# A transformer decoder block on one core: the exponentials of self-attention transposed by VectorE in 32x32 blocks, and the product with v on sixteen 32x32 array tiles

**Profiler page.** The page is one execution under the profiler, slowest core; times in us unless marked ns, Lnnn a source line. Parts: engine busy times, 40 slices in busy tenths (PEclk is TensorE's granted clock), DMA queues, the critical chain, the costliest instruction groups (busy, mean ns, idle before and its releaser), DMA issues.

```text
span 299.8 us, 9750 instructions
## 1 busy us (share of the span) xinstructions
PE 283.1 (94%) x3458; PEld 228.7 (76%) x3470; DVE 224.0 (75%) x423; ACT 237.7 (79%) x641; POOL 173.0 (58%) x368
## 2 busy tenths in 40 slices
PE   7897999999999999999999999999999999999664
PEld 6465777787888887779798888788878877788443
DVE  1149758585765655999948888898687979999994
ACT  0669988977289578999998769997888798698682
POOL 8234058154746691387745584526538878767861
PEclk9999999999999999999999999999999999999999
DMA  7999100000000000000000000000000000010012
GB/s 212 343 366 357 57 1 3 2 0 2 3 3 3 2 2 2 1 2 2 1 21 20 3 2 20 2 4 2 17 3 3 8 12 2 2 38 20 20 52 70
DMA packets 12103, 12.67 MB, mean 42 GB/s; under 512 B 1685, under 2 KB 11289, under 8 KB 12057
## 3 DMA queue, kind: packets, MB, share of 16 engines
q1 hardware_dynamic: 10648, 11.40, 11.6%
q10 hardware_dynamic: 1408, 0.67, 0.8%
HBM read 9.96 MB, written 2.10 MB: 40 GB/s over the span
## 4 chain that ended last, share of the span: by engine, by line
PE 71%; POOL 9%; DVE 7%; issue 6%; DMA 3%; ACT 2%; SPq 1%; DVEq 0%; POOLq 0%; ACTq 0%
PE bank L1947 8%; PE bank L2141 8%; PE bank L2150 7%; PE bank L2029 7%; PE quad L2114 5%; PE bank L2132 5%; PE quad L2008 4%; PE bank L1953 4%; PE quad L2091 3%; PE bank L2041 3%; PE bank L2170 3%; DMA xres<-in_x 3%; PE bank L2189 2%; PE bank L1941 2%; PE bank L1980 2%
## 5 line engine op out<-in xcount | busy, mean ns | idle before, releaser
L964 ACT ACTIVATE c_p<-quad 77x512 f32<-77x512 f32 x64 | 33.8, 596 | 7.3 <-PE quad L2118 7.3
L927 ACT ACTIVATE a_p<-bank 128x512 f32<-128x512 f32 x48 | 27.2, 608 | 7.7 <-PE bank L2029 7.4
L918 ACT ACTIVATE a_sB<-quad,a_nmB 128x256 f32<-128x256 f32 x64 | 29.8, 491 | 4.2 <-DVE a_nmB L1454 4.1
L2141 PE MATMUL bank<-c_y,xw_s 128*128 128x128 f32 x256 | 32.0, 278 | 0.4 <-DVE c_y L1520 0.4
L2141 PEld LDWEIGHTS bank<-c_y,xw_s 128*128 128x128 f32 x256 | 30.1, 192 | 1.4 <-issue 1.0
L2150 PE MATMUL bank<-xw_s,c_h 128*128 128x256 f32 x128 | 30.8, 383 | 0.0
L1501 DVE TENSOR_REDUCE c_nm<-quad 128x16 f32<-128x1232 f32 x16 | 23.0, 1436 | 7.6 <-PE quad L2091 7.3
L2150 PEld LDWEIGHTS bank<-xw_s,c_h 128*128 128x128 f32 x128 | 23.2, 190 | 3.1 <-ACT c_h L973 0.2
L1604 DVE SCALAR_TENSOR_TENSOR f_h<-bank,f_s,fb_s 128x512 f32<-128x512 f32 x28 | 20.4, 743 | 6.9 <-PE bank L2170 4.1
L918 ACT ACTIVATE a_sA<-a_mA,a_nmA 128x128 f32<-128x128 f32 x64 | 25.2, 411 | 0.0
L973 ACT ACTIVATE c_h<-bank,xb_s 128x128 f32<-128x128 f32 x64 | 18.3, 374 | 7.1 <-PE bank L2141 7.1
(11 more groups left out here) (167 smaller groups left out, 778.1 us busy)
## 6 DMA issues: line engine op xcount, KB each, us to landing
out<-f_o SPq DMA_DIRECT2D x16, 128.0 KB, 1.7
xres<-in_x SPq DMA_DIRECT2D x1, 1536.0 KB, 10.0
c_p<-in_wqT SPq DMA_DIRECT2D x2, 512.0 KB, 7.0
c_p<-in_wo SPq DMA_DIRECT2D x1, 1024.0 KB, 9.7
f_h<-in_fw1T SPq DMA_DIRECT2D x1, 1024.0 KB, 12.2
fw_t<-in_fw2T SPq DMA_DIRECT2D x1, 1024.0 KB, 11.2
xw_s<-in_xw SPq DMA_DIRECT2D x2, 512.0 KB, 9.4
fb_s<-in_fb SPq DMA_DIRECT2D x1, 512.0 KB, 6.4
```

Source lines behind the costliest of these rows:

```text
L918: nc.scalar.activation(s[:, r, c, :], scores, ACT.Exp, bias=nm[:, r, c:c + 1], accum_out=a_sum[:, qt, c, r:r + 1]).then_inc(sa.sem["act"], 1)
L927: nc.scalar.activation(dst, src, ACT.Copy).then_inc(sa.sem["act"], 1)
L964: nc.scalar.activation(c_p[0:M, :, qt * P:(qt + 1) * P].rearrange("p (c j g) t -> p c j g t", c=KC, g=Q2)[:, :, j, :, :], quad[0:M, j, :]. ...
L2141: last = mm(bank("xm", f"w1{t}", i)[:, m * P:(m + 1) * P], xw1_s[:, c, m * P:(m + 1) * P], c_y[:, t, c, :], start=c == 0, stop=c == KC - 1)
```

**Old kernel.**

| | before |
|---|---|
| time, median of 3 | 301.73 us (301.1 to 301.98) |
| span of the profiled execution | 299.8 us |
| TensorE matmuls busy | 283.1 us (94%), 3458 |
| TensorE weight loads busy | 228.7 us (76%), 3470 |
| VectorE busy | 224.0 us (75%) |
| ScalarE busy | 237.7 us (79%) |
| GpSimd busy | 173.0 us (58%) |
| chain that ended last | TensorE 71%, GpSimd 9%, VectorE 7%, issue 6% |
| TensorE, 40 slices | 90% or more busy from slice 5 to slice 37 |
| granted TensorE clock | full in every slice |

**Task.**

```python
def _L0_attn_ref(x, wq, wk_down, wv_down, wk_up, wv_up, wo):
    scale = HEAD_DIM ** (-0.5)
    q = (x @ wq).reshape(Bq, Tq, N_KV, N_REP, HEAD_DIM)
    k_lat = (x @ wk_down).reshape(Bq, Tq, N_KV, D_LAT)
    v_lat = (x @ wv_down).reshape(Bq, Tq, N_KV, D_LAT)
    k = jnp.einsum('bkhl,ld->bkhd', k_lat, wk_up)
    v = jnp.einsum('bkhl,ld->bkhd', v_lat, wv_up)
    scores = jnp.einsum('bqhrd,bkhd->bhrqk', q, k) * scale
    scores = jnp.where(causal, scores, jnp.finfo(scores.dtype).min)
    probs = jax.nn.softmax(scores, axis=-1)
    y = jnp.einsum('bhrqk,bkhd->bqhrd', probs, v)
    y = y.reshape(Bq, Tq, N_HEADS * HEAD_DIM)
    return y @ wo

x = x + _L0_attn_ref(_layernorm(x, axis=-1), ...)
x = x + _L0_xattn_ref(_layernorm(x, axis=-1), ctx_768, ...)
x = x + _L0_ffn_ref(_layernorm(x, axis=-1), ...)
```

**Modification.** The layout of the exponentials becomes one tile `a_s` per batch with, for each head slot, A's 128 keys and B's 256 keys side by side. `sa_tr` and `sa_copy` go; a new VectorE element `sa_T` transposes each 32x32 block of it where it stands, into `a_t`, four instructions a batch, each 128 partitions by 768 elements. A key then sits in the partition of its place within its block of 32, in the quadrant of its query's block. So every quadrant needs all of v: a new SyncE element `sp_v4` stores v to DRAM and loads it back into all four quadrants as `a_v4`. `so_pv` becomes 104 matmuls a batch on 32x32 tiles (row quadrant a = block of 32 queries, column quadrant r = head), 40 of them with 128 columns and 64 with 64, adding up over the key blocks in `quad`. `so_y` is one VectorE instruction a batch instead of two. All queues are put in another order, the arithmetic of the other stages stays.

```diff
+        a_v4 = [sb(f"a_v4{n}", [P, TT * Q4, 2 * L]) for n in range(2)]
-        a_sA = sb("a_sA", [P, 4, KC, P])
-        a_sB = sb("a_sB", [P, 4, KC, T])
+        a_s = sb("a_s", [P, 4, KC, P + T])
-        a_p = sb("a_p", [P, KC, 4, 3, P])
+        a_t = sb("a_t", [P, 4, KC, P + T])
...
 QUAD_EMPTIED = {
     ("sa", "suA"): ("dve", ("mkA",)),
     ("sa", "suB"): ("act", ("exB01", "exB11", "exB21", "exB31")),
+    ("so", "pv"): ("dve", ("y",)),
...
+            def sp_v4(i):
+                sp.wait_ge(*sp_.after("act", "v", i))
+                sp.dma_start(vrows[i].rearrange("(t p) l -> p t l", p=P), a_v[i % 2][:, :, :]).then_inc(st_v, 16)
+                sp.wait_ge(st_v, 16 * (i + 1))
+                sp.wait_ge(*so.after("pe", "pv", i - 2))
+                for a in range(4):
+                    sp.dma_start(a_v4[i % 2][a * L:(a + 1) * L, :, :].rearrange("p (t b) l -> p t b l", t=TT),
+                                 vrows[i].rearrange("(t b p) l -> p t b l", t=TT, b=Q4)).then_inc(ld_v4[i % 2], 16)
...
             def sa_exp(i, u, r):
-                act.wait_ge(*sa.after("pe", f"tr{u}{r // 2 if u == 'A' else r}", i - 1))
+                act.wait_ge(*sa.after("dve", f"T{r}", i - 1))
...
-            def sa_copy(i, u, n):
-                act.wait_ge(*sa.after("pe", f"tr{u}{n}", i))
-                for c in range(KC):
-                    act.wait_ge(*so.after("pe", f"pv{c}", i - 1))
-                dst, src = transposed_scores(i, u, n)
-                nc.scalar.activation(dst, src, ACT.Copy).then_inc(sa.sem["act"], 1)
...
+            def sa_T(i, r):
+                for u in ("A", "B"):
+                    dve.wait_ge(*sa.after("act", f"ex{u}{r}1", i))
+                dve.wait_ge(*so.after("pe", "pv", i - 1))
+                nc.vector.transpose(a_t[:, r, :, :].rearrange("p c k -> p (c k)"), a_s[:, r, :, :].rearrange("p c k -> p (c k)")).then_inc(sa.sem["dve"], 1)
+
+            def so_y(i):
+                dve.wait_ge(*so.after("pe", "pv", i))
                 dve.wait_ge(*so.after("act", "rd", i))
                 dve.wait_ge(*so.after("pe", "wo", i - 1))
-                nc.vector.tensor_tensor(a_y[:, c, :], bank("so", f"pv{c}", i)[:, 0:T], a_rd[:, c, :], op=ALU.mult).then_inc(so.sem["dve"], 1)
+                def by_quadrant(t):
+                    return t[:, :, :].rearrange("p c (t a k) -> p a (c t) k", t=TT, a=Q4)
+
+                nc.vector.tensor_tensor(by_quadrant(a_y), quad[:, :, 0:T // Q4 * KC].rearrange("p a (n k) -> p a n k", k=L), by_quadrant(a_rd),
+                                        op=ALU.mult).then_inc(so.sem["dve"], 1)
...
-            def sa_tr(i, u, n):
-                free("sa", f"tr{u}{n}", i)
-                dst = bank("sa", f"tr{u}{n}", i)
...
-                for b in range(4):
-                    last = nc.tensor.transpose(dst[:, b * P:(b + 1) * P], src[b], ident[:, :])
-                last.then_inc(sa.sem["pe"], 1)
-
-            def so_pv(i, c):
-                free("so", f"pv{c}", i)
...
-                dst, v = bank("so", f"pv{c}", i), a_v[i % 2]
-                for t in range(TT):
-                    for r in range(4):
-                        last = mm(dst[r * L:(r + 1) * L, t * P:T], v[:, t, group(r) * L:(group(r) + 1) * L], a_p[:, c, r, 2 * t:2 + t, :],
-                                  start=t == 0, stop=t == TT - 1)
+            def so_pv(i):
+                if quads.emptied("so", "pv", i):
+                    pe.wait_ge(*quads.emptied("so", "pv", i))
+                pe.wait_ge(ld_v4[i % 2], 64 * (i // 2 + 1))
+                for r in range(4):
+                    pe.wait_ge(*sa.after("dve", f"T{r}", i))
+                for b in range(2 * Q4):
+                    kt, kq = divmod(b, Q4)
+                    for a in range(kq if kt else 0, Q4):
+                        for r in range(4):
+                            rows, cols = slice(a * L, (a + 1) * L), slice(r * L, (r + 1) * L)
+                            v = a_v4[i % 2][rows, b, group(r) * L:(group(r) + 1) * L]
+                            p = a_t[rows, r, :, :].rearrange("p c (t k) -> p c t k", t=3)
+                            y = quad[cols, a, 0:KC * TT * L].rearrange("p (c t k) -> p c t k", c=KC, t=TT)
+                            if kt == 0 and b <= a:
+                                last = mm(y, v, p[:, :, 0:TT, b * L:(b + 1) * L], start=b == 0, stop=False)
+                            else:
+                                last = mm(y[:, :, 1, :], v, p[:, :, 1 + kt, kq * L:(kq + 1) * L], start=False, stop=kt == 1 and kq == a)
                 last.then_inc(so.sem["pe"], 1)
...
             def so_wo(i):
-                for c in range(KC):
-                    pe.wait_ge(*so.after("dve", f"y{c}", i))
+                pe.wait_ge(*so.after("dve", "y", i))
```

The queues of batch 1 show how the order changes around it (TensorE, before and after):

```diff
-        sa.suA.1 sp.k.2 sa.trB1.0 sa.trA0.0 sa.trB2.0 sa.suB.1 so.rd.0 pro.v6.0 so.pv1.0 so.pv0.0 sp.q.2 pro.v3.0
-        so.wo.0 sa.trB3.1 pro.v4.0 sa.suA.2 sa.trA0.1 sa.trB2.1 sp.xT.3 sa.trB1.1 sa.trA1.1 sa.suB.2 sa.trB0.1
+        sa.suB.0 sp.q.1 pro.k1.0 sp.k.1 pro.k3.0 pro.wvo.0 sa.suA.1 sa.suB.1 sp.xT.2 so.rd.0 sp.k.2 sp.v.1 sp.q.2
+        sp.xT.3 so.pv.0 pro.v4.0 sa.suA.2 so.wo.0 sp.k.3 sa.suB.2 sp.v.2 sp.q.3 sp.xT.4 pro.v0.0 xp.xT.0 pro.v7.0
```

More of the change, by code:

```diff
@@ L442, in decoder_kernel @@
         ld_sh = sem("ld_sh")
+        ld_v4 = [sem(f"ld_v4{n}") for n in range(2)]
+        st_v = sem("st_v")
         ld_q = [sem(f"ld_q{c}") for c in range(KC)]
@@ L474, in decoder_kernel @@
         KH = B * M // 2
[L476 to L481 removed]
         def group(r):
             return head_at(0, r) // 4
+        vrows = [nc.dram_tensor(f"vrows{i}", (T, 2 * L), F32).ap() for i in range(B)]
         block = ctx.enter_context(nc.Block())
@@ L1059, in _ @@
             sp_v(0)
+            sp_xT(1)
             f2_pre(0)
+            sa_exp(0, "A", 2)
+            sa_exp(0, "A", 0)
+            sa_exp(0, "A", 1)
+            sp_q(1)
+            sa_exp(0, "B", 0)
+            sa_exp(0, "B", 1)
+            sa_exp(0, "B", 2)
+            sa_exp(0, "B", 3)
+            sp_k(1)
+            sa_exp(0, "A", 3)
+            pro_k(3)
             pro_wvo()
-            sp_xT(1)
             pro_k(1)
-            sa_exp(0, "A", 2)
-            sa_exp(0, "A", 1)
@@ L1101, in _ @@
+            sp_xT(2)
+            so_rd(0)
+            sa_exp(1, "A", 0)
+            f2_pre(1)
+            sa_exp(1, "B", 0)
+            sa_exp(1, "B", 2)
+            sa_exp(1, "B", 1)
+            sa_exp(1, "B", 3)
+            sp_k(2)
+            sp_q(2)
+            sp_v(1)
+            sp_xT(3)
+            sa_exp(1, "A", 2)
+            sa_exp(1, "A", 3)
+            sp_v(2)
+            sp_k(3)
+            sp_q(3)
+            sa_exp(2, "B", 2)
+            sp_xT(4)
             xp_xT(0)
-            so_rd(1)
@@ L1166, in _ @@
+            xs_exp(1, 1, 2)
             f1_qT(0, 1)
-            xm_relu(1, 0)
-            sa_copy(3, "B", 2)
-            xs_mT(2, 0)
-            so_rd(3)
-            sa_copy(3, "A", 0)
-            sp_q(5)
+            f1_pre(0)
+            f1_gelu(0, 0)
+            so_rd(3)
+            f1_pre(1)
+            f2_ssq(0, 0)
+            xs_mT(2, 1)
+            f1_gelu(0, 1)
+            f2_pre(2)
+            sa_exp(4, "B", 3)
+            sa_exp(4, "B", 1)
+            sa_exp(4, "B", 2)
@@ L1173, in _ @@
+            sa_exp(4, "B", 0)
+            sp_xT(6)
+            xm_relu(1, 1)
+            sa_exp(4, "A", 1)
+            xm_relu(1, 0)
+            sa_exp(4, "A", 2)
             xs_exp(2, 0, 2)
-            xs_mT(2, 1)
+            sa_exp(4, "A", 0)
+            xs_exp(2, 0, 1)
+            xs_exp(2, 0, 0)
             xs_exp(2, 0, 3)
-            xs_exp(2, 0, 0)
-            xs_exp(2, 0, 1)
-            xm_relu(1, 1)
-            f1_qT(0, 0)
+            f2_pre(3)
+            sa_exp(4, "A", 3)
@@ L1227, in _ @@
+            sa_exp(5, "B", 2)
+            sa_exp(5, "B", 0)
+            xm_relu(2, 0)
+            xp_q(3)
+            so_rd(4)
+            sa_exp(5, "A", 0)
+            sa_exp(5, "A", 2)
+            f2_hT(0, 1)
+            sp_v(6)
+            sa_exp(5, "A", 1)
+            f1_qT(1, 1)
+            xm_relu(2, 1)
+            xs_mT(3, 0)
+            f1_qT(1, 0)
+            sp_xT(7)
+            xs_exp(3, 0, 1)
             xp_xT(4)
-            xm_relu(2, 1)
+            xs_exp(3, 0, 3)
@@ L1677, in _ @@
+            sa_inv(0, "B")
+            sp_ln(3)
+            sa_mask(1, "A")
+            sa_max(1, "A")
+            sa_inv(0, "A")
+            sa_max(1, "B")
+            sa_T(0, 3)
+            pro_abs()
+            so_y(0)
+            sp_ln(4)
+            sa_inv(1, "B")
             pro_v(4)
             sa_mask(2, "A")
-            sa_inv(1, "A")
-            sp_ln(4)
-            sa_inv(1, "B")
-            sa_max(2, "B")
+            so_resid(0)
+            xp_ln(0)
+            sa_T(1, 2)
@@ L1705, in _ @@
             xs_max(1, 1)
             xo_T(0, 1)
+            xp_ln(2)
             sa_max(3, "B")
```

(242 more changed lines are left out.)

1454 lines of the change are left out of this document (589 added, 865 removed).

**Predicted.** The prediction took TensorE to bound the kernel: 283.1 - 40.5 + 28 = 271 us busy, plus 16.7 us idle, made 288 us. Launch difference and better packing left it at 288 us, range 279 to 301.

**Effect.** Change in run time: +7.3%.

| | before | after |
|---|---|---|
| time, median | 301.5 us | 323.85 us |
| ratio, 95% interval | | 1.0725 (1.0682 to 1.0769) |
| span of the profiled execution | 299.8 us | 320.6 us |
| TensorE matmuls busy | 283.1 us | 286.6 us |
| TensorE not busy (span less busy) | 16.7 us | 34.0 us |

The account below looks back on a forecast made before the run.

Parts of the forecast that it names:

- What bounds the kernel: Whole kernel: TensorE bounds it, busy for 283.1 of 299.8 us, with its gaps at the two ends.
- What goes from TensorE: Self-attention on TensorE: 192 transposes of exponentials, 28.3 us, and the old product with v, 12.2 us, go: 40.5 us.
- The price of a small matmul: Self-attention's new product: 832 matmuls on 32x32 tiles, limited by issue, at a cautious 34 ns each: 28 us.
- TensorE's idle time as it was, and the full clock: Final sum: TensorE's present idle time of 16.7 us was added unchanged to 271 us of work, with no clock loss counted.
- VectorE's load: VectorE: 32 transposes of about 1.0 us add 32 us, ending near 255 us, almost as tight as TensorE.
- The strongest other side: Small matmuls cost 55 ns or more, 46 us in all; VectorE work and quad turns add waits: 306 us; slower 0.15.

**Why the prediction was wrong.**

**What bounds the kernel: half right.** It was read from TensorE's 94% busy time that TensorE bounds the kernel, and concluded that each microsecond taken from it shortens the span. Adding works nearly so: 12 wide matmuls a batch, which raised TensorE's busy time by 24 us, made the kernel 20.6 us longer. Taking away does not: with three of four TensorE transposes left out of the kernel before, 14.4 us of TensorE's time, it took 297.31 instead of 301.8 us, a gain of 4.5. Of the rest some 5 us went to the half clock and 2.7 to waits. In the chain of work that ended last TensorE's share fell from 71% to 63%, while VectorE's rose from 7 to 11% and ScalarE's from 2 to 9%.

**What goes from TensorE: the term was too large.** 40.5 us were taken off, the groups' busy times. The groups overlap their neighbours, and what they really added to TensorE's busy time was 34.4 us.

**The price of a small matmul: a wrong unit, nearly cancelled.** 34 ns was the pace of a record of cross-attention's packed product, and was charged to each of 832 matmuls. A float32 matmul here is two records, so the same row says 67 ns a matmul. What the new product took is 13.5 ns a record and 27 ns a matmul, and it added 22.3 us to TensorE's busy time, instead of the 28 forecast. The Trainium skill, "TensorE: Matmul & The Clock Gate", Wait — 56ns, not 53.3ns?, puts the smallest distance between the starts of two matmuls at about 25 ns; the records of this product, on sixteen tiles, start 13 ns apart (208 in 2.7 us), so here the measurement decides.

With both terms right TensorE's busy time would have been 271 us, as forecast; that the two errors cancel is luck. The changed kernel's is 286.6 us.

**The step that failed: TensorE's idle time as it was, and the full clock.** The sum added the old idle time of 16.7 us to the new work, at the clock of the kernel before. The changed kernel's TensorE is not busy for 34.0 us, and 25 us of its matmuls ran at 1.2 instead of 2.4 GHz, which costs 12.5 us of busy time. The Trainium skill, same page, HAM oscillation — how this bites in real kernels, counts the loss as half of the time at the low clock; that agrees with eight records of the output projection, most of which lie in such a stretch: 3.41 us there and 1.89 us at the full clock. By the forecast's way of adding up, with the terms put right, the span would be 271 + 16.7 = 287.7 us; it is 320.6. Two causes make these 32.9 us.

**The main cause of the kernel's being slower: a long burst of small matmuls costs twice its busy time, because TensorE runs out of instructions.** Added alone to the kernel before, a burst of 104 small matmuls a batch cost 45.1 us for 22.8 us of busy time, while wide matmuls with the same busy time, added at the same place, cost 20.6 us. The difference of 24.5 us is in the main stops that no other engine explains (13.0 us) and matmuls at the half clock behind them (20 us, half of that lost). In the changed kernel the dose shows the same: with 56 of the 104 matmuls it took 299.95 us, with all 323.85, so that 10.4 us of product cost 23.9 us; from 16 to 56 matmuls 8.0 us of product had cost 4.1 us. In the changed kernel five such stops took 8.3 us, and the half clock behind four of them cost 6.8 more.

The stops are waits for instructions. TensorE's instructions come in blocks of 256, by transfers of 16 KB. All eight stops of the kernel before with bursts added lie exactly where one block ends and the next begins, the five of the changed kernel within the few records that are missing in its trace, and TensorE resumes 1.2 to 1.7 us after the transfer of a block has ended. In front of these stops, once the inputs were loaded, a block took 3.3 to 3.65 us with the stop in it, while the product goes through 256 instructions in 1.7 us. The fastest block of the kernel before took 4.9 us, so that it never ran out. With the product cut into three parts with other work between them the blocks took 3.2 to 3.7 us, the stops stayed, smaller, and the kernel took 328.09 us.

What makes the clock fall is open in part: it fell behind four of the five stops and not behind the fifth, and in other runs behind stops of 0.85 to 1.5 us that were not a product's. The wide matmuls differ from the small ones in the size of the tiles as well as in the number of instructions; many short instructions on large tiles were not tried.

**The second cause, and the larger part of the miss: the relief had little to give.** With the product nearly left out (16 of 104 matmuls) the changed kernel still took 295.87 us, 5.7 less than before, although TensorE had lost 31 us of work. Added up as in the forecast its span would be 269 us; it is 292.5, so that some 23 of the 32.9 us are there without a long burst: 12.9 us more of waits, nearly all in the middle of the span, and the rest half clock and matmuls that overlap their neighbours less. The rest of the product then adds 28.0 us for 18.5 us of work, the other 9 us; why these are fewer than the 15.1 us counted at the stops is open. Cutting VectorE's transposes short in that kernel as well, 18 us less of busy time, gave only 2.5 us more. So VectorE's load, forecast as almost as tight as TensorE's, was not what held it; in the changed kernel with its whole product the same cut gave 7 us. The end of the new queues is not it: in the last 30 us TensorE is not busy for 10.2 us against 9.7 before, and the half clock there costs 2.8 us. Which waits hold the middle, and whether a better order would shorten them, stays open.

**The strongest other side was named, with the wrong price.** Slower was given 15%, at 306 us, by small matmuls of 55 ns and new waits. The matmuls took 27 ns, and the loss came from between them.

**An adaptation of the old order of the queues was slower still.** The new mechanism in an adaptation of the old order took 379.6 us, 56 more than in the new one: ahead of its first two products TensorE waited 7.4 and 8.0 us for ScalarE's exponentials. That another order would be faster is not excluded.

**What to carry to other kernels.**

A busy share of 94% says what more work costs and not what less work gives: before moving a cost, leave part of it out in a run and see what comes back. Price a group by what it adds to the engine's busy time, and count records against matmuls of the source before dividing. Treat several hundred short instructions in a row as a cost of their own: here a block of 256 TensorE instructions took some 3.5 us where it had to be waited for, bursts of 224 were free of stops and bursts of 416 were not, and nothing between was measured. Count the instructions ahead of an unexplained stop: a number that repeats, as 193 and multiples of 256 did here, names the supply of instructions. And read the row of the granted clock beside the busy row: a stop of 1.5 us can cost as much again in slower matmuls behind it.

**What the hardware showed unexpectedly.**

- Sixteen 32x32 tiles in float32 took 13.5 ns a record with 64 and 128 columns mixed, against 34 ns with four tiles and 128 columns.
- TensorE stopped for 1.45 to 1.94 us in or behind five of eight bursts of 416 instructions, and in the kernel before with such bursts added eight times, for 0.6 to 2.2 us. Each of these stops lies at the end of a block of 256 of its instructions. With bursts of 224 instructions it did not stop for them.
- The granted clock fell to 1.2 GHz for 3.4 us behind stops of 1.45 us, and with 16 of the 104 matmuls a batch once behind one of 0.85 us; behind other stops of 1.5 us it did not fall.
- A VectorE transpose in 32x32 blocks of 128x768 float32 took 958 ns, 30 us for all 32 (32 were forecast); one of 128x32 took 190 ns.
